# Two row tiles' first half sums between the last transposes of the projection, context splits one step earlier, and four bank pairs in the last stage

### Which function is being tuned?

```python
def attention(teacher_logits, teacher_features, Wq, bq, Wk, bk):
    query = einsum('bnc,dc->bnd', teacher_features, Wq) + bq      # d = 128
    key = einsum('bnc,dc->bnd', teacher_features, Wk) + bk
    attention = softmax(einsum('bnd,bmd->bnm', query, key), axis=-1)
    return einsum('bln,bmn->blm', teacher_logits, attention)

def ffn(x, ...):            # 8 experts, the best 2 of each row, hidden 704
    ...                     # scores = sigmoid(xt @ gate_w.T), rows sorted by expert
    routed_out = grouped_swiglu(routed_in, w1, w2, w3, counts)    # bfloat16
    shared = silu(xt @ sw1.T) * (xt @ sw3.T) @ sw2.T              # float32
    return shared.at[tok_idx].add(routed_out)

x = x + attention(layernorm(x), ctx, Wq, bq, Wk, bk)
x = x + ffn(layernorm(x), ...)
```

### What does the change do?

The first halves of `sums` of row tiles 0 and 1 (columns 0 to 511, in `pa` and `pb`) are issued around `att_turn` of tile 7; the second halves come after, each with the following turns. ScalarE and VectorE copy tile 6's attention ahead of other work of the eighth step, split row tile 1 in that step, and take the first row statistics one step later. Context splits 6 and 7 are made in steps 3 and 4, not 4 and 5. The last stage's tiles go round `pa`, `pc`, `pb`, `pd`. Its loads are issued in another order: the residual tile 0 ahead of hidden tile 3, hidden block 1 once the first gathered rows are there, block 2 before the third store.

```diff
-        split_in = {0: (3,), 1: (4,), 2: (5,), 4: (6,), 5: (7,)}
+        split_in = {0: (3,), 1: (4,), 2: (5,), 3: (6,), 4: (7,)}
...
+        def last_bank(t):
+            return (m.pa, m.pc, m.pb, m.pd)[t % 4]
...
             eng.wait_ge(s.p_dn, ET)
-            load_h0(3)
             for t in range(4):
                 load_xd(t)
+                if t == 0:
+                    load_h0(3)
+            eng.wait_ge(s.d_yd[0], 16 * TOPK)
             load_hb(1)
-            load_hb(2)
             for t in range(NT):
+                if t == 2:
+                    load_hb(2)
...
             for step in range(AHEAD):
                 exponent(step)
+                if step == AHEAD - 1:
+                    att_high(step - 1)
                 scaled(step)
                 for u in units_of[step]:
                     unit_high(u)
-                if step >= 1:
+                if 1 <= step < AHEAD - 1:
                     att_high(step - 1)
                 for g in split_in.get(step, ()):
                     split_ctx(g)
                 if step == AHEAD - 2:
                     x_high(0)
+                if step == AHEAD - 1:
+                    x_high(1)
...
-                if t + 1 < NT:
+                if 2 <= t + 1 < NT:
                     x_high(t + 1)
...
             for step in range(AHEAD):
                 maximum(step)
                 inverse(step)
+                if step == AHEAD - 1:
+                    att_low(step - 1)
                 for u in units_of[step]:
                     unit_low(u)
-                if step >= 1:
+                if 1 <= step < AHEAD - 1:
                     att_low(step - 1)
                 for g in split_in.get(step, ()):
                     split_ctx(g)
                 if step == AHEAD - 2:
                     x_low(0)
+                if step == AHEAD - 1:
+                    x_low(1)
                     row_stats(0)
...
-                if t + 1 < NT:
+                if 2 <= t + 1 < NT:
                     x_low(t + 1)
...
             def summed(t):
                 eng.wait_ge(s.p_dd, t + 1)
-                eng.tensor_tensor(m.xd[t % 4][:], (m.pa, m.pc)[t % 2][:].rearrange("p h n -> p (h n)"),
+                eng.tensor_tensor(m.xd[t % 4][:], last_bank(t)[:].rearrange("p h n -> p (h n)"),
                                   m.xd[t % 4][:], ALU.add).then_inc(s.v_o, 1)
...
             for u in range(4):
                 unit(u)
             eng.wait_ge(s.c_pool, CONSTS)
-            for step in range(AHEAD + 1):
+            for step in range(AHEAD):
                 energy(step)
                 for u in units_of[step]:
                     unit(u)
                 if step >= 1:
                     att_turn(step - 1)
 
+            energy(AHEAD)
+
+            eng.wait_ge(s.v_attl, BT // 2)
+            eng.wait_ge(s.v_ul, NU - 1)
+            eng.wait_ge(s.v_xl, 1)
+            sums(0, range(DC), halves=(0,))
+            att_turn(AHEAD - 1)
+            eng.wait_ge(s.v_xl, 2)
+            eng.wait_ge(s.a_exp, AHEAD)
+            sums(1, range(DC), halves=(0,))
             for t in range(NT):
                 u = t + AHEAD
                 eng.wait_ge(s.v_xl, t + 1)
                 if t >= 2:
                     eng.wait_ge(s.v_x1, t - 1)
-                else:
+                if t == 0:
+                    att_turn(u)
                     eng.wait_ge(s.v_ul, NU)
-                    eng.wait_ge(s.a_exp, AHEAD)
-                if t == 0:
-
-                    eng.wait_ge(s.v_attl, BT // 2)
-                    sums(t, range(DC), halves=(0,))
-                    att_turn(u)
-                    sums(t, range(DC), halves=(1,)).then_inc(s.p_mm, 1)
+                    sums(0, range(DC), halves=(1,)).then_inc(s.p_mm, 1)
                     energy(u + 1)
                     continue
                 eng.wait_ge(s.v_attl, BT * (t // BT + 1))
+                if t == 1:
+                    sums(1, range(0, 4), halves=(1,))
+                    att_turn(u)
+                    sums(1, range(4, DC), halves=(1,)).then_inc(s.p_mm, 1)
+                    x2_turn(0)
+                    energy(u + 1)
+                    continue
                 sums(t, range(0, 4))
                 if u < NT:
                     att_turn(u)
...
             def second(t):
-                to = (m.pa, m.pc)[t % 2]
+                to = last_bank(t)
                 eng.wait_ge(s.v_hl, 2 * (t + 1))
-                if t >= 2:
-                    eng.wait_ge(s.v_o, t - 1)
+                if t == 2:
+                    eng.wait_ge(s.a_y, ET)
+                    eng.wait_ge(s.v_y, ET)
+                if t >= 4:
+                    eng.wait_ge(s.v_o, t - 3)
                 hh, hl = m.hh[t % 3], m.hl[t % 3]
                 passes = [(h, w, c) for c in range(HC - 1)
                           for h, w in ((hh, m.wd_h), (hh, m.wd_l), (hl, m.wd_h))]
```

### What did one profiled run look like?

How to read it: one execution, slowest core, us unless ns; L and a number is a source line. 1 busy time by engine, 2 the same in 40 slices (tenths; PEclk the granted TensorE clock), 3 DMA queues, 4 the chain that set the end, 5 groups by cost and what they waited for, 6 DMA issues and landing times.

```text
span 1858.7 us, 25815 instructions
## 1 busy us (share of the span) xinstructions
PE 1817.3 (98%) x8763; PEld 1316.9 (71%) x8823; DVE 788.1 (42%) x1361; ACT 539.8 (29%) x742; POOL 198.1 (11%) x310
## 2 busy tenths in 40 slices
PE   8799999999999999999999999999999999899999
PEld 6588888888877778778778655555555555588887
DVE  5666566566633322223223123333222233356665
ACT  6544444444324323333232012211111122111110
POOL 1000110111101101111011000000000000222221
PEclk9899999999999999999999999999999999999999
DMA  6436555447635443243335896642666771567674
GB/s 240 172 124 206 174 163 167 146 158 224 211 118 163 142 138 110 102 147 123 104 130 176 172 252 132 136 98 69 141 140 143 166 165 45 207 231 261 254 256 147
DMA packets 198615, 299.83 MB, mean 161 GB/s; under 512 B 86112, under 2 KB 128224, under 8 KB 194528
## 3 DMA queue, kind: packets, MB, share of 16 engines
q1 hardware_dynamic: 173136, 205.10, 35.8%
q0 software_dynamic: 15136, 74.46, 15.1%
q10 hardware_dynamic: 10224, 18.62, 2.7%
HBM read 207.69 MB, written 107.48 MB: 170 GB/s over the span
## 4 chain that ended last, share of the span: by engine, by line
PE 93%; DVE 2%; DMA 2%; ACT 1%; issue 1%; POOL 0%; SPq 0%; ACTq 0%; DVEq 0%; POOLq 0%
PE ps_a L1489 14%; PE ps_c L1561 12%; PE ps_b L1489 12%; PE ps_b L1573 10%; PE ps_a L1427 9%; PE ps_b L1427 9%; PE ps_a L1561 6%; PE ps_a L1612 6%; PE ps_c L1612 6%; PE ps_d L1401 3%; PE ps_c L1395 2%; PE ps_d L1585 1%; DMA we<-in_w 1%; PE ps_c L1502 1%; PE ps_c L1503 1%
## 5 line engine op out<-in xcount | busy, mean ns | idle before, releaser
L1561 PE MATMUL ps_c<-we,rt_gt 128*128 x1123 | 306.3, 353 | 4.9 <-POOLq L670 2.1
L1489 PE MATMUL ps_a<-xt,wu 128*128 128x512 f32 x1152 | 266.1, 390 | 0.0
L1489 PEld LDWEIGHTS ps_a<-xt,wu 128*128 128x128 f32 x1152 | 215.6, 188 | 44.8
L1489 PE MATMUL ps_b<-xt,wu 128*128 128x512 f32 x960 | 224.1, 392 | 0.0
L1489 PEld LDWEIGHTS ps_b<-xt,wu 128*128 128x128 f32 x960 | 180.7, 189 | 38.2
L1561 PE MATMUL ps_a<-we,rt_gt 128*128 x545 | 207.3, 380 | 0.0
L1573 PE MATMUL ps_b<-we,rt_ht 128*128 x828 | 194.2, 379 | 2.7 <-DVE rt_ht L1286 1.1
L1561 PEld LDWEIGHTS ps_c<-we,rt_gt 128*128 128x128 bf16 x1136 | 111.1, 98 | 97.5 <-issue 5.5
L1573 PEld LDWEIGHTS ps_b<-we,rt_ht 128*128 128x128 bf16 x852 | 83.3, 98 | 98.3 <-issue 2.1
L890 ACT ACTIVATE rl_sil<-ps_c 128x192 f32<-128x192 f32 (+1 forms) x142 | 58.1, 461 | 312.1 <-PE ps_a L1561 312.1
L1295 DVE TENSOR_TENSOR rt_rh<-rl_sil,ps_c 128x192 bf16<-128x192 f32 x71 | 25.2, 354 | 283.5 <-ACT rl_sil L890 283.5
(11 more groups left out here) (213 smaller groups left out, 2433.0 us busy)
## 6 DMA issues: line engine op xcount, KB each, us to landing
we<-in_w POOLq DMA_DIRECT2D x16, 1408.0 KB, 15.5
y_d<-rl_y ACTq DMA_DIRECT2D x71, 256.0 KB, 2.8
rows_xraw<-in_xt SPq DMA_DIRECT2D x32, 512.0 KB, 4.6
rows_xr<-in_x SPq DMA_DIRECT2D x32, 512.0 KB, 3.5
x_d<-rows_xr SPq DMA_DIRECT2D x32, 512.0 KB, 3.5
xt_d<-rows_x2t SPq DMA_DIRECT2D x32, 512.0 KB, 3.6
hid_xo<-x_d SPq DMA_DIRECT2D x32, 512.0 KB, 4.9
late_xd<-x_d SPq DMA_DIRECT2D x32, 512.0 KB, 3.6
```

The costliest lines, as they stand in the source:

```text
L1489: ins = eng.matmul(bank[:, i], m.wu[k][:, hw, c, :], xb[:, hx, c, :], start=first and c == 0, stop=last and c == DC - 1)
L1561: ins = eng.matmul(to, m.gt[t % GR][:, c, :], m.we[:, bass.ds(place + (c * 2 * HID + first), cols)], start=c == 0, stop=c == DC - 1)
```

### What were the times without the change?

| what | before |
|---|---|
| time, median of 3 (lowest to highest) | 1859.1 us (1857.01 to 1859.62) |
| profiled execution, its own time | 1860.36 us |
| its span | 1858.7 us |
| mean granted TensorE clock | 0.993 |
| TensorE matmul busy | 1817.3 us (98%) |
| VectorE busy | 788.1 us (42%) |
| ScalarE busy | 539.8 us (29%) |
| GpSimd busy | 198.1 us (11%) |
| TensorE's share of the chain that ended last | 93% |

### What did the forecast say?

TensorE was taken to bound the kernel, busy 98% of the span. Gains of 2 + 5.8 + 8.0 = 15.8 us took 1859.1 to 1843.3 us; predicted 1843 us, 8 times in 10 between 1839.5 and 1849.

### What happened to the run time?

| | before | after |
|---|---|---|
| time, median of six runs (lowest to highest) | 1858.73 us (1857.01 to 1861.49) | 1843.36 us (1842.66 to 1847.13) |
| profiled execution, own time / span | 1860.36 / 1858.7 us | 1847.13 / 1845.5 us |
| TensorE matmul busy | 1817.3 us | 1817.0 us |
| mean granted TensorE clock | 0.993 | 0.997 |

What follows compares the result with a forecast made beforehand.

Steps and rivals of the forecast that it cites:

- The last stage: Last stage: four pairs end the third tile's 5.91 us wait and its 2.1 us slower run; 8.0 us gained.
- The last transposes: Around tile 7's turn: 24 matmuls on either side remove 8.05 us, less 2.3 us new pause; 5.8 us gained.
- The new pause at tile 9's turn: Turn of tile 9: only 12 matmuls, 2.7 us, stand between its energies and it; 2.3 us charged.
- The projection: Projection: two earlier splits own over half of TensorE's 3.9 us waits, partly replaced by unit copies; 2 us gained.
- The way to a slower kernel: Pauses only move, to tile 9's turn and a late hidden block; earlier splits delay maxima 3 us: 1862 us; slower 0.02.

Runs made afterwards that it cites:

- the part around the last transposes alone: Kernel before plus early half sums, tile 6's copies ahead, row tile 1 split in eighth step, later row statistics: 1851.57 us, ratio 0.9957.

### Why was the prediction right, and where it was not?

**The cause.** Two pauses of TensorE and the slow clock behind each are what the change takes away. With the four bank pairs alone the kernel took 1851.3 us, with the part around the last transposes alone 1851.6 us, both against 1859.5 us before. Their sum, 8.2 + 7.9 = 16.1 us, agrees with the 15.1 us measured for the whole: each of the three numbers is uncertain by 2.4 to 2.8 us.

**The total.** Forecast was 15.8 us less, 1843 us; it came to 1843.4 us. The forecast was the sum of three terms, of which two held and one did not.

**The last stage, forecast 8.0 us.** This held. The third tile waited 5.91 us for a pair whose sum needed the first gathered rows, and then ran 2.1 us slower than the tile ahead of it. With four pairs alone the stage took 251.5 us and not 259.8 us, 8.3 us less, while the gathered rows came as late as before. The prediction had counted the loads as harmless and given them no gain. That is right beside four pairs. With two pairs the new load order gave 3.8 us by the medians, and 6.2 us in the last stage of its trace: the gather then lands 4.0 us sooner, the wait falls to 1.9 us, and nearly no slow restart follows. Whoever tried the two parts one by one must not add what they find, for both remove the same wait.

**The last transposes, forecast 5.8 us.** A turn is the eight transposes of one tile's attention. The forecast was that half sums of row tiles 0 and 1, 24 matmuls each, fill the wait at tile 7's turn. This held, a little low: the traces have 6.3 us from the energies of tile 8 to those of tile 10. The wait of 6.55 us and its slow restart of 1.5 us went. The new pause at tile 9's turn was foreseen, at 2.3 us; it is 1.82 us. The timeline after shows its path: the energies of tile 9 start at 102.78 us, VectorE adds the sums first and takes the maximum at 104.34 us, ScalarE has the exponent at 105.60 us, splits a row tile at 106.70 us, and scales at 107.64 us, while TensorE has 12 matmuls to do. Both sets of early sums are needed: without those of tile 1 the turn of tile 8 waited 3.83 us, the stretch was 3.4 us longer, and the kernel took 1850.4 us. As a ratio to the kernel before, that is 6.3 us above the changed kernel, uncertain by about 4 us, so the 3.4 us of the trace may be the whole of it. The new place of tile 6's copies was not tried by itself. The turn of tile 7 needs them: before, VectorE ended its copy at 89.3 us and the turn started at 89.5 us, while 24 matmuls put ahead of that turn would have ended at about 88.2 us (an estimate, 5.5 us behind the energies of tile 8). So the sums alone would have left some 1.2 us of the wait. After, the copy ends at 87.0 us and the turn starts at 90.1 us.

**The projection, forecast 2 us.** This step failed. It said that two earlier splits take away over half of the 3.9 us that TensorE waited for split context, save a part that the copies of units 12 and 13 would hold back. The waits for split context did fall, to 1.6 us, but waits for those copies grew to 6.6 us, and the stretch up to the energies of tile 8 was no shorter: 83.2 us after, 81.3 us before. Of this, 1.0 us stands there already by the scaling of tile 1 (34.18 us against 33.16 us), before any of the moved splits. The other 0.9 us is the price of the move: a single wait of 3.48 us ahead of unit 14, with that unit at the lower clock behind it (4.4 us and not 2.7 us), so that TensorE came to the turn of tile 6 later than the other engines needed it to. With the splits put back and the rest of the change kept, this 0.9 us was gone from the trace (two traces with the splits forward have this wait and this loss); in the time it can't be seen, 0.9921 of the time before against 0.9919 with the whole change. The steps are set not by TensorE at full clock but by ScalarE and VectorE, in a round trip from one maximum to the next (maximum, exponent, reciprocal, scaling, the projection's copies, the attention's copies, split), of 7.07 us without a split and 8.75 us with one. The same number of splits lies in these steps in either order, and from the first maximum to the last they take 50.9 us in both. With both splits cut to 64 of 512 columns, and nothing changed on TensorE, it took 47.2 us. A wait of TensorE that names the split is a symptom there; taking that releaser away makes the next one in the same round trip the releaser. TensorE comes into it only at the lower clock: in one trace, in which unit 12 ran mostly at it, a step of 9.33 us took 10.42 us.

**What is luck.** With the terms as measured, 0, 6.3 and 8.3 us, the sum is 14.6 us, and 13.7 us with the 0.9 us that the projection lost. Both lie within the interval of the measured gain, 12.6 to 17.5 us. That the forecast, with 2 us that were never gained, came within 1 us of it is luck: two terms were a little low, and the unchanged middle of the kernel alone varies by 3 us.

**The way to a slower kernel** that was named, pauses that only move, happened in the projection alone, and cost 0.9 us there. The maxima were not held up by 3 us, and no hidden block that landed late made TensorE wait.

### What carries over to other kernels?

Before a wait is counted as a gain, look at what the releaser itself waits for. If the other engines run a closed round trip whose period equals the step, only less work in that trip helps, and a reordering inside it moves the wait to another name, or gathers short waits into a long one that costs clock. A wait for a free buffer behind a late transfer can be ended by more buffers or by an earlier transfer; measure one with the other in place before paying for both. And when matmuls that are ready are used to cover another engine's latency, count the matmuls left for the latencies that follow, as they now have less cover.

### What did the runs show of the hardware?

**What a pause costs in clock is not a fixed sum.** In the kernel before, the wait of 6.55 us was followed by a turn and 24 matmuls in 7.86 us. With only the last stage's loads changed, the same wait (6.56 us) at the same place was followed by the same work in 9.17 us. Work done in each 10 us behind it, before and then with that load order (busy us of each engine, granted clock, share and rate of the DMA engines):

```profile
90.00:100.00 10.00, 10.00 (x47) 8.53 (x46) 4.14 (x9) 6.48 (x8) 0.00 (x0) 0.87 0.27 96
```

```profile
90.00:100.00 10.00, 10.00 (x42) 8.41 (x41) 3.83 (x8) 5.52 (x8) 0.00 (x0) 0.72 0.28 98
```

The granted clock is 0.87 in one and 0.72 in the other, so the stretch was longer at the lower of the two levels, 1.2 GHz and not 2.4 GHz. At full clock the work takes 6.35 us, so one and the same wait cost 1.5 or 2.8 us on top. Short waits show it too: the wait of 1.85 us at 53.8 us was followed by a granted clock of 0.83 from 50 to 60 us in the kernel before, and in the changed kernel a wait of 1.86 us at 54.8 us left it at 1.00:

```profile
50.00:60.00 10.00, 8.15 (x36) 6.40 (x35) 4.09 (x6) 7.12 (x11) 1.06 (x2) 0.83 0.73 257
```

```profile
50.00:60.00 10.00, 8.14 (x45) 6.56 (x44) 6.87 (x8) 6.31 (x8) 1.06 (x2) 1.00 0.80 265
```

What TensorE did ahead of either wait is the same program. The Trainium skill, "TensorE: Matmul & The Clock Gate", section "What's actually happening", says that the monitor behind the gate is not started with the kernel, so that the point of transition varies from run to run. These traces agree with that; they don't prove it.

**Loads that another engine issued delayed a gather by about 4 us.** The gathered rows are fetched by GpSimd's indirect transfers, the hidden tiles and blocks by SyncE's. With these asked for later, VectorE waited 11.53 us for the first rows and not 15.57 us. Over all the traces it waited 14.5 to 15.9 us in three with the old load order and 11.3 to 12.0 us in five with the new one. The Trainium skill, "DMA: Bandwidth & Descriptors", section "Queues, rings and completion order", says that each DMA engine takes turns between the queues that have work for it. The trace agrees in direction: queues of different issuers are not independent.

**The unchanged middle is not constant.** The same instructions between tile 10 and the last stage took 1477.8 to 1481.2 us over eight traces. The longest wait that varied there is TensorE's for the first expert's tiles, 1.0 to 2.1 us; where the rest comes from was not found.
